# Loading Layer 2's weights behind the first regroup, later GpSimd gates, and one sample per pair-product matmul in a recommendation model

**Profiler page.** The page is one execution under the profiler, slowest core; times in us unless marked ns, Lnnn a source line. Parts: engine busy times, 40 slices in busy tenths (PEclk is TensorE's granted clock), DMA queues, the critical chain, the costliest instruction groups (busy, mean ns, idle before and its releaser), DMA issues.

```text
span 183.7 us, 3846 instructions
## 1 busy us (share of the span) xinstructions
PE 167.6 (91%) x1632; PEld 126.8 (69%) x1632; DVE 74.7 (41%) x145; ACT 68.8 (37%) x110; POOL 99.7 (54%) x112
## 2 busy tenths in 40 slices
PE   2999998478899994999999989999998999999995
PEld 1434546337476873896887769877876898788893
DVE  4203598593644842433242455223315624311410
ACT  0575857635444422323332343134225412310203
POOL 4777777737777777577777774777773000000000
PEclk9999999999999999999999999999999999999999
DMA  3999979722475233322232342322223120000000
GB/s 110 335 363 385 387 219 334 262 64 45 97 218 187 49 67 89 67 79 67 57 56 47 77 95 52 93 50 58 55 53 82 23 47 12 4 0 0 0 4 0
DMA packets 10125, 19.70 MB, mean 107 GB/s; under 512 B 5638, under 2 KB 5770, under 8 KB 10108
## 3 DMA queue, kind: packets, MB, share of 16 engines
q1 hardware_dynamic: 6636, 12.62, 20.7%
q0 software_dynamic: 3328, 6.82, 16.2%
q10 hardware_dynamic: 144, 0.01, 0.0%
HBM read 18.00 MB, written 1.44 MB: 106 GB/s over the span
## 4 chain that ended last, share of the span: by engine, by line
POOL 43%; PE 27%; issue 16%; DMA 9%; DVE 2%; POOLq 1%; ACT 0%; DVEq 0%
POOL rows L376 43%; DMA rows<-in_emb,index 8%; PE acc L726 6%; PE acc L730 6%; PE acc L727 6%; PE feat L708 2%; PE turned L804 2%; PE feat L690 1%; PE feat L827 1%; DMA index_raw<-in_sparse 1%; PE turned L827 1%; DVE w1l L557 1%; POOLq L101 1%; PE feat L720 1%; PE turned L818 1%
## 5 line engine op out<-in xcount | busy, mean ns | idle before, releaser
L376 POOL DMA_INDIRECT rows<-in_emb,index x104 | 98.5, 948 | 39.1 <-issue 30.1
L726 PE MATMUL acc<-w1h,y_split 128*128 128x512 f32 x64 | 27.8, 434 | 0.1
L400 ACT COPY featT<-feat 128x512 f32<-128x512 f32 x16 | 17.4, 1086 | 23.1 <-PE feat L690 23.1
L730 PE MATMUL acc<-w1h,y_split 128*128 128x512 f32 x64 | 25.4, 397 | 0.0
L727 PE MATMUL acc<-w1l,y_split 128*128 128x512 f32 x64 | 25.2, 394 | 0.0
L690 PE MATMUL feat<-ident,rows 128*128 128x128 f32 x104 | 16.6, 276 | 6.2 <-DMA rows<-in_emb,index 5.7
L613 DVE SCALAR_TENSOR_TENSOR y_split<-turned,y_split 128x512 fp32r<-128x512 f32 x16 | 11.1, 691 | 27.6 <-ACT y_split L413 27.6
L690 PEld LDWEIGHTS feat<-ident,rows 128*128 128x128 f32 x104 | 12.5, 140 | 12.0 <-DMA rows<-in_emb,index 7.2
L726 PE MATMUL acc<-w2h,y_split 128*128 128x256 f32 x64 | 18.9, 295 | 0.0
L413 ACT ACTIVATE y_split<-turned 128x512 fp32r<-128x512 f32 x16 | 9.6, 598 | 23.8 <-PE turned L804 23.6
L730 PE MATMUL acc<-w2h,y_split 128*128 128x256 f32 x64 | 17.9, 280 | 0.0
(11 more groups left out here) (92 smaller groups left out, 250.6 us busy)
## 6 DMA issues: line engine op xcount, KB each, us to landing
w1r<-in_w SPq DMA_DIRECT2D x8, 512.0 KB, 13.9
w2r<-in_w SPq DMA_DIRECT2D x4, 512.0 KB, 6.4
rows<-in_emb,index POOLq DMA_INDIRECT x104, 2.9
w0r<-in_w_pairs SPq DMA_DIRECT2D x3, 512.0 KB, 7.6
pair_scratch<-dots SPq DMA_DIRECT2D x8, 104.0 KB, 2.4
top<-in_top_rows SPq DMA_DIRECT2D x1, 768.0 KB, 6.2
pair_scratch<-dots SPq DMA_DIRECT2D x8, 71.5 KB
v<-in_bw SPq DMA_DIRECT2D x1, 512.0 KB, 3.5
```

Source lines behind the costliest of these rows:

```text
L376: pool.indirect_dma_start(rows[:, i, :], None, table, bass.IndirectOffsetOnAxis(ap=index[:, c, i:i + 1], axis=0)).then_inc(s_gather[LOTS * ...
L400: nc.scalar.copy(*lot_out(h, j)).then_inc(s_fa, 1)
L726: nc.tensor.matmul(dst, ah, wh, start=first, stop=False)
L730: return nc.tensor.matmul(dst, al, wh, start=False, stop=end)
```

**Old kernel.**

| | before |
|---|---|
| median of 3 runs | 187.96 us (187.66 to 190.03) |
| profiled execution, time | 185.46 us |
| profiled execution, span | 183.7 us |
| PE busy | 167.6 us (91%) |
| DVE busy | 74.7 us (41%) |
| ACT busy | 68.8 us (37%) |
| POOL busy | 99.7 us (54%) |
| granted TensorE clock | 0.9 or more in all slices |

**Task.**

```python
def mlp(x, Ws, bs):
    for W, b in zip(Ws, bs):
        x = relu(x @ W + b)
    return x
# dense_x (512, 13), sparse_x (512, 26), emb (26, 6250, 128), all float32
bot_out = mlp(dense_x, [bw0, bw1, bw2], ...)              # 13 -> 512 -> 256 -> 128
gathered = stack([emb[t][sparse_x[:, t]] for t in range(26)], axis=1)
features = concatenate([bot_out[:, None, :], gathered], axis=1)   # (512, 27, 128)
Z = einsum('bnd,bmd->bnm', features, features)
interact = Z[:, LI, LJ]                                   # the 351 pairs i > j
x = concatenate([bot_out, interact], axis=1)              # (512, 479)
return mlp(x, [tw0, tw1, tw2, tw3, tw4], ...)   # 479 -> 1024 -> 1024 -> 512 -> 256 -> 1
```

**Modification.** Layer 2's four weight pieces are issued by SyncE after both halves of chunk 0 have been regrouped, instead of as soon as the bottom MLP is done. None of them goes through PSUM any more (`hi_back` is called for pieces 0 to 11 alone), and their splits move into chunk 0 of ScalarE's and VectorE's order. GpSimd's gates stand at later gathers, the wait for Layer 0 at gather 38 becomes one for the ninth turned lot, and the gates for the last chunk's products (`dots_gate` for the last two halves) go. `sample_pairs`, which formed two samples' products in one matmul for the second half of chunks 0 to 2, goes; `single_samples` does all.

```diff
--- before.py
+++ after.py
@@ -34,7 +34,6 @@
 LOT = 4
 LOTS = -(-GATHERS // LOT)
 QUADS = P // QUAD
-PAIR_COLS = QUAD + FEATS
 GROUPS = HALF // QUADS
 BANKS = 4
 BANK_GROUPS = GROUPS // BANKS
@@ -224,11 +223,6 @@
         s_piece = [sem(f"weights{n}_in") for n in range(total)]
 
 
-        BACK = UPPER + 2
-
-        def back_bank(n, x):
-            return acc[x] if n < UPPER else turned[x]
-
         PARTS = 2 * (CHUNKS - 1)
         part_banks = [turned[g % 2] for g in range(PARTS)]
 
@@ -256,18 +250,18 @@
             block_ = feat[QUAD * q:QUAD * q + FEATS, :].rearrange("n (g c) -> n c g", c=GROUP_COLS)
             return dots[HALF * h:HALF * h + FEATS, :, at:at + GROUPS], block_[:, q * FEATS:q * FEATS + COLS, :]
 
-        FIRST_LOT_GATE, LOTS_GATE, LAYER0_GATE = 14, 28, 38
+        FIRST_LOT_GATE, LOTS_GATE, NEXT_LOT_GATE = 15, 30, 38
 
         def layer1_gate(c):
-            return HALVES * GATHERS * c + 44
+            return HALVES * GATHERS * c + 45
 
         def layer2_gate(c):
-            return HALVES * GATHERS * c + 63
+            return HALVES * GATHERS * c + 64
 
         def dots_gate(half):
             if half < HALVES:
-                return 21 + 12 * half
-            return GATHERS * half + (24 if half % HALVES == 0 else 17)
+                return 21 + 13 * half
+            return GATHERS * half + (25 if half % HALVES == 0 else 19)
 
         block = ctx.enter_context(nc.Block())
 
@@ -284,10 +278,6 @@
             sp.dma_start(v2[:], bw[2]).then_inc(s_v[2], 16)
             for n in range(UPPER):
                 load_piece(n)
-            sp.wait_ge(s_bot, 1)
-            for n in range(UPPER, total):
-                load_piece(n)
-
             def scratch_out(c, h):
 
                 sp.wait_ge(s_za, HALVES * c + h + 1)
@@ -329,6 +319,8 @@
                     scratch_out(c, h)
                     pairs_back(c, h)
                 if c == 0:
+                    for n in range(UPPER, total):
+                        load_piece(n)
                     sp.dma_start(top[:], flat(top_rows, 0, [[0, P], [1, T1 + T2]])).then_inc(s_top, 16)
                     sp.dma_start(w3[:], w3_in).then_inc(s_w3, 16)
                 else:
@@ -356,9 +348,9 @@
                     pool.wait_ge(s_ft, 1)
                 if g == LOTS_GATE:
                     pool.wait_ge(s_ft, HALVES * LOTS)
-                if g == LAYER0_GATE:
-                    pool.wait_ge(s_l[0], 1)
-                for half in range(HALVES * CHUNKS):
+                if g == NEXT_LOT_GATE:
+                    pool.wait_ge(s_ft, HALVES * LOTS + 1)
+                for half in range(HALVES * (CHUNKS - 1)):
                     if g == dots_gate(half):
                         pool.wait_ge(s_z, half + 1)
                 for c in range(CHUNKS):
@@ -484,8 +476,6 @@
             dots_out(0, 1)
             for g in range(PARTS - 2, PARTS):
                 bot_part_out(act, nc.scalar.copy, g, s_prea)
-            for n in range(UPPER, UPPER + 2):
-                weight_hi(n)
 
             def chunk(c):
                 end = c == CHUNKS - 1
@@ -505,12 +495,17 @@
                         feature_lot(c + 1, 0, 0)
                 split_hi(0, c, 1)
                 if c == 0:
-                    for n in range(UPPER + 2, total):
-                        weight_hi(n)
+                    weight_hi(UPPER)
                 if not end:
                     feature_lot(c + 1, 0, 2)
+                    if c == 0:
+                        weight_hi(UPPER + 1)
                     dots_out(c + 1, 0)
+                    if c == 0:
+                        weight_hi(UPPER + 2)
                     feature_lot(c + 1, 1, 0)
+                    if c == 0:
+                        weight_hi(UPPER + 3)
                     feature_lot(c + 1, 1, 2)
                 split_hi(1, c, 0)
                 if not end:
@@ -551,10 +546,10 @@
 
                 raw_, hi, lo = pieces[n]
                 for x in range(2):
-                    if n < BACK:
+                    if n < UPPER:
                         cols = slice(x * NB, (x + 1) * NB)
                         dve.wait_ge(s_wb, 2 * n + x + 1)
-                        ins = nc.vector.tensor_tensor(lo[:, cols], raw_[:, cols], back_bank(n, x), ALU.subtract)
+                        ins = nc.vector.tensor_tensor(lo[:, cols], raw_[:, cols], acc[x], ALU.subtract)
                     else:
                         dve.wait_ge(s_wh, n + 1)
                         for at in range(x * NB, (x + 1) * NB, LO_COLS):
@@ -637,8 +632,6 @@
             feature_lot(0, 1, 3)
             dots_out(0, 1)
             weight_lo(11)
-            for n in range(UPPER, UPPER + 2):
-                weight_lo(n)
 
             def chunk(c):
                 end = c == CHUNKS - 1
@@ -651,25 +644,30 @@
                 split_lo(0, c, 0)
                 copy_out(0, c, 1)
                 split_lo(0, c, 1)
+                if c == 0:
+                    weight_lo(UPPER)
                 if not end:
                     feature_lot(c + 1, 0, 1)
-                if c == 0:
-                    for n in range(UPPER + 2, total):
-                        weight_lo(n)
-                    dve.wait_ge(s_top, 16)
-                if not end:
                     bot_feature(c + 1, 0)
                     feature_lot(c + 1, 0, 3)
                     bot_feature(c + 1, 1)
                     dots_out(c + 1, 0)
+                if c == 0:
+                    dve.wait_ge(s_top, 16)
                 copy_out(1, c, 0)
+                if c == 0:
+                    weight_lo(UPPER + 1)
                 if not end:
                     feature_lot(c + 1, 1, 1)
+                    if c == 0:
+                        weight_lo(UPPER + 2)
                     feature_lot(c + 1, 1, 3)
                 split_lo(1, c, 0)
                 copy_out(1, c, 1)
                 if not end:
                     dots_out(c + 1, 1)
+                if c == 0:
+                    weight_lo(UPPER + 3)
                 split_lo(1, c, 1)
                 copy_out(2, c, 0)
 
@@ -697,19 +695,7 @@
                 pe.wait_ge(s_fa, 2 * half + 2)
                 pe.wait_ge(s_fd, 2 * half + 2)
                 pe.wait_ge(s_fb, half + 1)
-                (sample_pairs if h == 1 and c < CHUNKS - 1 else single_samples)(h)
-
-            def sample_pairs(h):
-
-                for g in range(GROUPS):
-                    for q in range(0, QUADS, 2):
-                        samples = featT[:, h, QUADS * g + q:QUADS * g + q + 2, :]
-                        at = g * GROUP_COLS + q * FEATS
-                        ins = nc.tensor.matmul(
-                            feat[QUAD * q:QUAD * q + PAIR_COLS, at:at + 2 * FEATS].rearrange("n (s m) -> n s m", s=2),
-                            samples.rearrange("d s n -> d (s n)")[:, 0:PAIR_COLS], samples[:, :, 0:FEATS],
-                            start=True, stop=True)
-                ins.then_inc(s_z, 1)
+                single_samples(h)
 
             def single_samples(h):
 
@@ -744,13 +730,10 @@
                 if n == 0:
                     pe.wait_ge(s_identr, 1)
                     pe.wait_ge(s_h0, 2)
-                if n == UPPER:
-                    pe.wait_ge(s_prea, PARTS // 2 + 1)
-                    pe.wait_ge(s_pred, PARTS // 2 - 1)
                 pe.wait_ge(s_wh, n + 1)
                 for x in range(2):
                     after(pe, s_wl, 2 * (n - 1) + x + 1)
-                    nc.tensor.matmul(back_bank(n, x), ident_r, pieces[n][1][:, x * NB:(x + 1) * NB],
+                    nc.tensor.matmul(acc[x], ident_r, pieces[n][1][:, x * NB:(x + 1) * NB],
                                      start=True, stop=True).then_inc(s_wb, 1)
 
             def layer0(c, half, k, end=False):
@@ -795,7 +778,8 @@
 
                 pe.wait_ge(s_e[layer], 2 * c + half + 1)
                 if layer == 0 and c == 0 and half == 0:
-                    pe.wait_ge(s_wl, 2 * BACK)
+                    pe.wait_ge(s_prea, PARTS // 2 + 1)
+                    pe.wait_ge(s_pred, PARTS // 2 - 1)
                 elif layer == 0 and half == 0:
                     after(pe, s_y3, 2 * c)
                 elif layer == 0:
@@ -898,9 +882,7 @@
             for half in range(2):
                 pe.wait_ge(s_wl, 2 * (UPPER - 1) + half + 1)
                 bot_times_w0(acc_of(0, half), 0, half)
-            hi_back(UPPER)
             turn_lot(1, 0, 0)
-            hi_back(UPPER + 1)
 
             def chunk(c):
                 end = c == CHUNKS - 1
```

**Effect.** The kernel now needs 2.4% less time.

| | before | after |
|---|---|---|
| median of 10 runs each | 187.54 us | 183.06 us |
| lowest and highest | 186.83 to 190.03 us | 182.25 to 185.00 us |
| profiled execution, time | 185.46 us | 182.27 us |
| profiled execution, span | 183.7 us | 180.4 us |

The ratio of the times is 0.9759, with a 95% interval of 0.9717 to 0.98: 4.5 us faster. Medians are over all timed runs; the ratios leave out executions in a slower state, which this program has too. The profiled executions differ by 3.2 us only: the first trace of before was faster than each of its ten timed runs, which the last experiment takes up.

What follows compares the result with a forecast made beforehand. TensorE, nearly always busy from 85 us, sets the end; GpSimd's gathers set when rows arrive. Terms 1.7 + 0.9 + 0.3 + 0.4 - 0.5 = 2.8 us off 187.96 give 185.2 us, range 183.2 to 188.0.

Steps and rivals of the forecast that it cites:

- The loads: Around 29 to 36 us: moving Layer 2's loads behind the regroup removes TensorE's 2.42 us wait; 1.7 us gain.
- The cap: VectorE's previous work ends at 34.3, so pair products at 42.10 and the regroup move forward 1.7 us, not 2.4.
- The gates: Later waits let gathers out earlier: row waits near 73 us shrink by 0.9, the gap at 78.30 goes, 0.3.
- the 2.70 us gap at 41.37: GpSimd's gap, in which the later waits let gathers go out; GpSimd then leads by 2.4 to 2.7 us.
- Single products: Three halves: twice the matmuls but not longer, 1.93 us against 2.07 for pairs; 0.4 us gain.
- The back products: For Layer 2's first two pieces, about 2.3 us at 48.15 to 50.43, in the regroup's shadow; counted as nothing.
- Losses: Four weight splits between Layer 1's copies, the last ahead of VectorE's remainder at 79.52; 0.5 us lost.

Runs made afterwards that it cites:

- the last experiment: The kernel before, run again unchanged for a second trace of it: 188.32 us.

**Why the prediction missed.**

The prediction said 185.2 us, 2.8 us of gain, 183.2 at the least; the kernel takes 183.06, a gain of 4.5. The main cause of the gain is the place of the four weight loads. With them put back behind the bottom MLP, and everything else of the change kept, the kernel took 187.55 us, 0.9945 of before against 0.9759: 3.5 us. Moved alone with their splits and without the back products, they gave 3.1 us (ratio 0.9837, from four runs). The gates come second, with 2.3 us.

- **The loads, sized at 1.7 us; 3.1 to 3.5 measured.** This was the step that failed most. The mechanism was right: a gather issued at 29 us no longer lands late, and TensorE's wait for it is gone. The prediction let VectorE's earlier work cap the gain, and read this from one trace, at full clock throughout, where the wait was 2.42 us. The cap itself held: against that trace VectorE's copy and the pair products both come 2.2 us earlier, of which 0.4 stand already at the first set of products (27.48 and 27.07 us). But a second trace of the unchanged kernel (188.32 us, near its median) waits 3.57 us and then works at the lower clock: products of 512 columns take 0.63 us in place of 0.40, from 36.67 us on. Both traces have the first set of products at the same time (27.02 and 27.07 us); the change then has the copy 2.5 us earlier (36.28 to 33.76), the pair products 3.6 (43.45 to 39.88) and Layer 0 3.7 (53.31 to 49.58). So the longer wait gives 2.5 us where 1.7 were counted, and the lower clock behind it costs one more. The Trainium skill, "TensorE: Matmul & The Clock Gate", section "HAM oscillation — how this bites in real kernels", tells of this pattern, a wait for a transfer that leaves the array at its low clock for the work that follows; the traces with the two longest waits agree (0.57 granted at 36 to 40 us behind 4.30 us, when the loads were early, and behind 3.57 us).
- **The gates, sized at 1.2 us (0.9 and 0.3); 2.3 measured.** With the old gates and all else changed the kernel took 185.75 us (0.9883). The direction was right and the place of the saving too: the wait for rows near 72 us was 1.83 and 0.67 us with the old gates and 0.66 in all with the new. The way there was wrong. The prediction had the later gates free GpSimd from the 2.70 us gap at 41.37; that gap came from the late rows, and so from the loads: with the loads early and the new gates it was still 2.12 us, with the loads late and the old gates it was gone. What the new gates take away is the wait for Layer 0, where GpSimd, with the loads late, stands 2.72 us (0.58 in the first trace of before). And behind TensorE's waits with the old gates the clock falls again (0.63 us for a product of 512 columns). Against the second trace of before, the change leads by 3.7 us at the products of 63.84, 5.0 at those of 73.33, 5.7 at 106.92 and 6.0 at 140.86: the later steps all follow the rows of a chunk's second half.
- **Single products, counted as 0.4 us of gain; no gain was measured, and alone they cost 4.5 us.** Alone they make the kernel slower by 2.4% (ratio 1.024, 1.0192 to 1.0288; medians 191.92 and 188.56 us). Within the change, putting the pairs back gave 182.62 us (0.9701, interval 0.9634 to 0.9767): about 1 us by the ratios and 0.4 by the medians, neither clear of the scatter. The prediction took one clean set of single products, 1.93 us, for all. The later sets do take about that (2.14 and 1.98 us in the change, 2.07 for pairs), but the one at 39.88 takes 3.36: 1.06 us of it idle before the last two records, part at the lower clock. In the kernel with single products alone that gap is 1.83 us and GpSimd waits 4.28 us at the gate on Layer 0. The price depends on the other parts: with the loads late and the old gates it was 0.9 us, so early loads have a part in the 4.5. That the gap is a fetch of instructions is argued only, from its fixed place and the 14th packet of the instruction queue.
- **The back products, counted as nothing: nothing in the traces speaks against it.** They stood in the shadow of the regroup. With them dropped and pairs of samples kept, TensorE waited 1.65 us for the regrouped pairs in place of 0.51. No run changed them alone.
- **Losses, counted as 0.5 us.** No lasting loss shows. Against the first trace 0.45 us of the lead is lost between 49.58 and 53.70 us, as TensorE now waits for Layer 0's third tile; that tile is no later for the new loads beside it (6.7 us from the copy of the products to its split, 6.6 and 6.7 in the two traces of before). TensorE comes to it sooner. The splits between Layer 1's copies left nothing either: the lead was 2.24 us at the pair products of 73.33 us and 2.27 us at the transposes of 88.03.

The loads and gates were sized too small and the single products too well, so part of the errors cancelled in the sum. The single shares do not add up without rest: loads 3.5, gates 2.3 and single products about -1 us make 4.8, for 4.5 measured.

What stays open: why the clock falls at 40 to 43 us in the traces with late loads also, behind single waits of 1.00 us or less in three of the four, and what the single products' gap is.

**What to carry over.**

When a trace shows a wait for a small gather, look at what bulk load was issued in the microseconds before it and whether its reader is much later; then move the load behind the last gather that the next stage needs. The moved loads do not spare the gathers beside them: in the change one issued at 50.33 lands 7.4 us later, but TensorE turns its rows at 60.42 and does not wait. Take the terms of a sum from an execution near the median: here one at full clock throughout hid half the price of a wait. Put gates of a pacing engine on the work that is really in its way, and ask of each gap whether the gate or late data made it. Judge a change of instruction count in the full kernel, not from one clean stretch.

**What the runs showed of the hardware.**

- Behind waits of 3.57 and 4.30 us for rows, of 2.92 with single products alone, and of 1.83 and 0.67 us with the old gates, TensorE's granted clock went to the lower of its levels (1.2 of 2.4 GHz): 512-column products took 0.63 us, and 0.40 at full clock. Behind one wait of 2.42 us it stayed full. Behind 1.72 and 0.62 us in the second trace of before it stayed full, behind 1.71 and 0.65 with single products alone it fell. So in these traces the length of the wait alone does not tell.
- On one chip the times of before went with the mean granted clock of the execution: 186.46 us at 1.0, 186.5 to 187.5 at 0.991 and 188.4 to 190.2 at 0.973. In the change they did not: 182.25 to 184.50 us at 0.991, 182.54 and 185.00 at 0.972. Over the timed runs both kernels have a mean clock of 0.983, so the change is not faster by a higher clock on the whole.
- A gather of 128 rows landed in 2.9 us in the median and, issued 3 us behind four 512 KB loads, in 6.25 us. The Trainium skill, "DMA: Bandwidth & Descriptors", section "Queues, rings and completion order", says that each DMA engine takes packets in turn from the queues that have work; a gather that is slowed and not stopped fits with that, no run here shows the order of the packets.
- 128 short products in a row met an issue gap of 1.06 to 1.83 us before the last two of the kernel's second such set, in each of four kernels; the first set, at 27 us, and the later ones had none. One more gap of this kind, 1.31 us, stood at 80.86 us, outside such a set, in the kernel with the loads early again.
